# VectorE's small statistics between its large operations, the gate in the xn bank two slots later, the searches in other slots

## The diff under test

On VectorE the two groups of layer norm statistics swap places: those of x are taken at the start of the slot, those of t (now for the block of the slot before, ST2 = 9) near the end. The small operations are put singly or in pairs between the large ones. The searches move from slots 2 and 4 to slots 4 and 6. On GpSimd the scaling of the probabilities goes from the front of the slot to its end. The stages TN and TT come one slot later and GATE two; the gate's matmuls write into the bank of the transposes of xn (ps_x) in place of that of tn (ps_t). ScalarE's and SyncE's operations within a slot are reordered.

```diff
-XN, XT, QKV, SC, PT, PV, LN2, TN, TT, GATE = 1, 2, 3, 5, 6, 7, 8, 9, 10, 11
+XN, XT, QKV, SC, PT, PV, LN2, ST2, TN, TT, GATE = 1, 2, 3, 5, 6, 7, 8, 9, 10, 11, 13
...
         pool.wait_ge(nmr_ready, n - 1 + 1)
         if has(TN + 2):
             pool.wait_ge(t_turned, n - TN - 2 + 1)
-    if has(SC):
-        k = (u - SC) % 2
-        b = pr[k].rearrange("p (a m) -> p a m", m=32)
-        pool.wait_ge(rc_ready, n - SC + 1)
-        pool.tensor_tensor(b, b, rc[k][:, :].unsqueeze(2).to_broadcast([P, G, 32]), ALU.mult)\
-            .then_inc(p_normed, 1)
-    if has(TN):
+        pool.sem_inc(tn_begun, 1)
         t = xt[(u - TN) % 8]
         k = (u - TN) % 2
         i = (u - 1) % 2
...
         pool.wait_ge(xn_ready, n - XT + 1)
         pool.tensor_tensor(b, xin[(u - XT) % 4].rearrange("p (j c) -> p j c", j=J), bp_sb[:, :].unsqueeze(1).to_broadcast([P, J, C]), ALU.add)\
             .then_inc(xb_ready, 1)
-    ln1, ln2 = has(0), has(LN2)
+    ln1, ln2 = has(0), has(ST2)
     lo, hi = (0 if ln1 else 4), (8 if ln2 else 4)
     i = u % 2
     if ln1 or ln2:
...
         pool.wait_ge(var_ready, n + 1)
         if has(2):
             pool.wait_ge(xn_ready, n - 2 + 1)
-        if has(LN2 + 2):
-            pool.wait_ge(tn_ready, n - LN2 - 2 + 1)
+        if has(TN + 1):
+            pool.wait_ge(tn_ready, n - TN - 1 + 1)
         pool.tensor_tensor(rstd[i][:, lo:hi], vareps[i][:, lo:hi], minus_half[:, lo:hi], ALU.pow)\
             .then_inc(rstd_ready, 1)
+    if has(SC):
+        k = (u - SC) % 2
+        b = pr[k].rearrange("p (a m) -> p a m", m=32)
+        pool.wait_ge(rc_ready, n - SC + 1)
+        pool.tensor_tensor(b, b, rc[k][:, :].unsqueeze(2).to_broadcast([P, G, 32]), ALU.mult)\
+            .then_inc(p_normed, 1)
 slots(pool, step)
             @block.tensor
...
         pe.wait_ge(tnT_ready, n - GATE + 1)
+        if has(XT + 1):
+            pe.wait_ge(xnT_ready, n - XT - 1 + 1)
+        else:
+            pe.wait_ge(l_ready, n - GATE)
         for q in range(4):
             hf, eh = q // 2, q % 2
-            ins = pe.matmul(ps_t[32 * q:32 * q + 32, 0:256], gwT[:, 32 * eh:32 * eh + 32],
+            ins = pe.matmul(ps_x[32 * q:32 * q + 32, 0:256], gwT[:, 32 * eh:32 * eh + 32],
                             tnT[(u - GATE) % 2][:, 256 * hf:256 * hf + 256], start=True, stop=True)
         ins.then_inc(gate_done, 1)
     if has(SC):
...
     if has(XT):
         pe.wait_ge(xn_ready, n - XT + 1)
         after(pe, xnT_ready, n - XT)
+        if has(GATE):
+            pe.wait_ge(l_ready, n - GATE + 1)
         for j in range(J):
             ins = pe.transpose(ps_x[:, P * j:P * j + P], xn[(u - XT) % 2][:, P * j:P * j + P],
                                ident[:, :])
...
           .then_inc(q_done, 1)
     if has(TT):
         pe.wait_ge(tn_ready, n - TT + 1)
-        after(pe, l_ready, n - TT)
+        after(pe, tnT_ready, n - TT)
         for j in range(J):
             ins = pe.transpose(ps_t[:, P * j:P * j + P], tn[(u - TT) % 2][:, P * j:P * j + P],
                                ident[:, :])
...
 dve.wait_ge(consts_set, 4)
 def step(n, u, has, chunk):
+    i = u % 2
+    ln1, ln2 = has(0), has(ST2)
+    lo, hi = (0 if ln1 else 4), (8 if ln2 else 4)
+    r = raw[i]
+    if ln1:
+        after(dve, mean_ready, n - 1)
+        wait_uses(dve, x_loaded, n, u, 0, 4, 16)
+        for j in range(J):
+            ins = dve.bn_stats(r[:, j, :], xin[u % 4][:, C * j:C * j + C])
+        ins.then_inc(raw_x_ready, 1)
+    if ln1 or ln2:
+        after(dve, cvar_ready, n)
+        if ln1:
+            dve.wait_ge(raw_x_ready, n + 1)
+        if ln2:
+            dve.wait_ge(raw_t_ready, n - ST2 + 1)
+        dve.tensor_tensor(mdiff[:, lo:hi], r[:, lo:hi, 1], r[:, lo:hi, 4], ALU.subtract)\
+           .then_inc(mdiff_ready, 1)
     if has(LN2):
         dve.wait_ge(xb_ready, n - LN2 + 1)
...
             wait_uses(dve, pbd_moved, n, u, PT + 2, 2, 64)
             dve.wait_ge(pv_done, n - PT - 2 + 1)
         dve.transpose(pT[k], pr[k]).then_inc(pT_ready, 1)
+    if ln1 or ln2:
+        dve.tensor_tensor(csum[:, lo:hi], r[:, lo:hi, 2], r[:, lo:hi, 5], ALU.add)\
+           .then_inc(csum_ready, 1)
+    if ln1 or ln2:
+        dve.wait_ge(mdiff_ready, n + 1)
+        dve.scalar_tensor_tensor(out=mdiff2[:, lo:hi], in0=mdiff[:, lo:hi], scalar=C / 4.0,
+                                 in1=mdiff[:, lo:hi], op0=ALU.mult, op1=ALU.mult)\
+           .then_inc(mdiff2_ready, 1)
     if has(SC):
         k = (u - SC) % 2
         s16 = ps_s[:, :].rearrange("p (a m) -> p a m", m=32)
         dve.wait_ge(scored, n - SC + 1)
         dve.tensor_reduce(mx[k][:, :], s16, X, ALU.max).then_inc(mx_ready, 1)
+    if has(XN) or has(TN):
+        lo1, hi1 = (0 if has(XN) else 4), (8 if has(TN) else 4)
+        m = (u - 1) % 2
+        dve.wait_ge(rstd_ready, n - 1 + 1)
+        dve.wait_ge(mean_ready, n - 1 + 1)
+        if has(XN + 2):
+            dve.wait_ge(xn_ready, n - XN - 2 + 1)
+        if has(TN + 2):
+            dve.wait_ge(tn_ready, n - TN - 2 + 1)
+        dve.scalar_tensor_tensor(out=nmr[m][:, lo1:hi1], in0=mean2[m][:, lo1:hi1], scalar=-0.5,
+                                 in1=rstd[m][:, lo1:hi1], op0=ALU.mult, op1=ALU.mult)\
+           .then_inc(nmr_ready, 1)
+    if ln1 or ln2:
+        dve.wait_ge(csum_ready, n + 1)
+        dve.wait_ge(mdiff2_ready, n + 1)
+        after(dve, var_ready, n)
+        dve.tensor_tensor(cvar[:, lo:hi], mdiff2[:, lo:hi], csum[:, lo:hi], ALU.add)\
+           .then_inc(cvar_ready, 1)
+    if has(SC):
         dve.wait_ge(mx_ready, n - SC + 1)
         if has(SC + 2):
             dve.wait_ge(pT_ready, n - SC - 2 + 1)
         dve.tensor_tensor(pr[k].rearrange("p (a m) -> p a m", m=32), s16,
                           mx[k][:, :].unsqueeze(2).to_broadcast([P, G, 32]), ALU.subtract)\
            .then_inc(shifted, 1)
...
     if ln1 or ln2:
...
         dve.wait_ge(cvar_ready, n + 1)
         after(dve, rstd_ready, n - 1)
         dve.scalar_tensor_tensor(out=vareps[i][:, lo:hi], in0=cvar[:, lo:hi], scalar=1.0 / C,
                                  in1=eps8[:, lo:hi], op0=ALU.mult, op1=ALU.add)\
            .then_inc(var_ready, 1)
...
     if u == 4 and chunk is not None:
+        dve.wait_ge(l_ready, CH * chunk + CH)
+        dve.wait_ge(early_copied, chunk + 1)
+        dve.wait_ge(chunk_kept, chunk + 1)
+    if has(LN2):
+        after(dve, mean_ready, n)
+        dve.wait_ge(t_ready, n - LN2 + 1)
+        for j in range(J):
+            ins = dve.bn_stats(raw[1 - i][:, 4 + j, :], xt[(u - LN2) % 8][:, C * j:C * j + C])
+        ins.then_inc(raw_t_ready, 1)
+    if u == 6 and chunk is not None:
         dve.wait_ge(v8_ready, chunk + 1)
         dve.wait_ge(chunk_summed, 2 * chunk + 1)
...
         dve.wait_ge(base_ready, chunk + 1)
         dve.tensor_scalar(kept_of_chunk[:, bass.ds(KEPT * chunk + K8, K8)], i8[:, :], 2.0,
                           base[:, 0:1], ALU.mult, ALU.add).then_inc(chunk_kept, 1)
...
+    if u == 7 and chunk is not None:
         dve.wait_ge(chunk_kept, chunk + 2)
         dve.tensor_scalar(base[:, :], base[:, :], float(CH * BT), None, ALU.add)\
            .then_inc(base_ready, 1)
+    if u == 4 and chunk is not None:
+        dve.max(v8[:, :], logits[:, :]).then_inc(v8_ready, 1)
+    if has(SC):
+        dve.wait_ge(exp_done, n - SC + 1)
+        dve.tensor_reduce(sm[k][:, :], pr[k].rearrange("p (a m) -> p a m", m=32), X, ALU.add)\
+           .then_inc(sm_ready, 1)
+    if ln1 or ln2:
+        after(dve, nmr_ready, n - 1)
+        dve.tensor_tensor(mean2[i][:, lo:hi], r[:, lo:hi, 1], r[:, lo:hi, 4], ALU.add)\
+           .then_inc(mean_ready, 1)
+    if has(SC):
+        dve.wait_ge(sm_ready, n - SC + 1)
+        if has(SC + 2):
+            dve.wait_ge(p_normed, n - SC - 2 + 1)
+        dve.reciprocal(rc[k][:, :], sm[k][:, :]).then_inc(rc_ready, 1)
 slots(dve, step)
```

More of the change, by code:

```diff
@@ L146, in metaformer_layer @@
         gwT_ready = sem("gwT_ready")
-        raw_ready = sem("raw_ready")
+        raw_x_ready = sem("raw_x_ready")
+        raw_t_ready = sem("raw_t_ready")
+        mean_ready = sem("mean_ready")
         mdiff_ready = sem("mdiff_ready")
@@ L176, in metaformer_layer @@
         t_ready = sem("t_ready")
+        tn_begun = sem("tn_begun")
         tn_ready = sem("tn_ready")
@@ L201, in slots @@
                     step(CH * c + (2 * CH + u), u, lambda k: True, c)
-            for n in range(NBLK, NBLK + CH + 7):
+            for n in range(NBLK, NBLK + CH + 8):
                 step(n, n % CH, lambda k, n=n: 0 <= n - k < NBLK, n // CH - 2)
@@ L255, in step @@
                 def step(n, u, has, chunk):
[L256 to L260, removed]
                     if has(PT):
@@ L267, in step @@
                                          pT[i][32 * g:32 * g + 32, :]).then_inc(pbd_moved[i], 16)
+                    if has(-2):
+                        if has(2):
+                            sp.wait_ge(xb_ready, n - 2 + 1)
```

(105 more changed lines are left out.)

## What the kernel has to compute

```python
x = x + window_attention(layernorm(x, eps=1e-6))     # windows of 4x4 tokens, 4 heads, + b_proj
t = x.reshape(16, 128 * 128, 128)
n = layernorm(t, eps=1e-5)
logits = einsum('bsd,ed->bse', n, gate_w) + gate_b
probs = softmax(logits, axis=1)                      # over the tokens
vals, idx = top_k(probs.transpose(0, 2, 1), 8)       # per image and expert
pooled = sum of the 8 picked tokens of n, weighted with vals
h = gelu(pooled @ weight1 + bias1);  o = h @ weight2 + bias2      # one row per image and expert
t = t + scatter_add(o * vals, idx)
```

## Baseline

| what | before |
|---|---|
| time, median of 3 | 4188.85 us |
| the profiled execution: its time / its span | 4189.26 us / 4187.5 us |
| VectorE (DVE) busy | 3757.6 us, 90% of the span |
| TensorE (PE) matmuls busy | 3695.6 us, 88% |
| ScalarE (ACT) busy | 3122.1 us, 75% |
| GpSimd (POOL) busy | 3086.1 us, 74% |
| mean granted TensorE clock, share of full speed | 0.969 |

### Its profile

How to read it: one execution, slowest core, us unless ns; L and a number is a source line. 1 busy time by engine, 2 the same in 40 slices (tenths; PEclk the granted TensorE clock), 3 DMA queues, 4 the chain that set the end, 5 groups by cost and what they waited for, 6 DMA issues and landing times. The chain is left out here.

```text
span 4187.5 us, 155052 instructions
## 1 busy us (share of the span) xinstructions
PE 3695.6 (88%) x52175; PEld 2839.0 (68%) x52685; DVE 3757.6 (90%) x11819; ACT 3122.1 (75%) x6546; POOL 3086.1 (74%) x3746
## 2 busy tenths in 40 slices
PE   8999999999999999999999999999999999994171
PEld 5777777777777777777777777777777777773161
DVE  7999999999999999999999999999999999997795
ACT  6788878888788878887888788887888788874020
POOL 6777777777777777777777777777777777775617
PEclk9999999999999999999999999999999999997585
DMA  4555455544555455544554554545545455454161
GB/s 127 142 141 145 140 141 143 142 140 141 143 145 140 140 142 142 140 140 140 145 143 140 141 142 141 140 140 144 144 140 141 142 142 140 140 165 128 49 239 38
DMA packets 372003, 581.92 MB, mean 139 GB/s; under 512 B 88688, under 2 KB 91312, under 8 KB 371952
## 3 DMA queue, kind: packets, MB, share of 16 engines
q1 hardware_dynamic: 366576, 572.43, 48.1%
q0 software_dynamic: 4096, 8.32, 0.7%
q10 hardware_dynamic: 1280, 0.53, 0.0%
HBM read 173.05 MB, written 138.94 MB: 75 GB/s over the span
## 5 line engine op out<-in xcount | busy, mean ns | idle before, releaser
L320 POOL TENSOR_TENSOR arena_c<-arena_c,rc 128x512 f32<-128x512 f32 x512 | 536.5, 1048 | 903.9 <-DVE rc L622 900.5
L328 POOL TENSOR_SCALAR tn<-arena_a,rstd,nmr 128x128 f32<-128x128 f32 x2048 | 914.2, 457 | 6.7 <-DVE nmr L610 6.7
L352 POOL TENSOR_TENSOR rstd<-vareps,minus_half 128x8 f32<-128x8 f32 (+1 forms) x520 | 845.0, 1625 | 10.9 <-DVE vareps L661 8.9
L525 ACT ACTIVATE arena_b<-arena_d,nmr,rstd 128x128 f32<-128x128 f32 x2048 | 846.6, 503 | 1.5 <-DVE nmr L610 1.5
L340 POOL TENSOR_TENSOR arena_a<-arena_d,bp_sb 128x512 f32<-128x512 f32 x512 | 651.7, 1273 | 1.1 <-ACT arena_b L525 1.1
L486 ACT ACTIVATE arena_c<-arena_c 128x512 f32<-128x512 f32 x512 | 323.7, 632 | 429.2 <-DVE arena_c L590 423.3
L409 PE MATMUL bank<-arena_b,w_sb 128*128 128x512 f32 x1024 | 577.1, 645 | 0.7 <-ACT arena_b L497 0.7
L402 PE MATMUL bank<-arena_b,arena_c 128*32 128x128 f32 x16384 | 544.5, 274 | 13.4 <-DMA arena_b<-arena_c 13.2
L441 PE MATMUL bank<-wp_sb,oT 128*128 128x128 f32 x4096 | 541.3, 275 | 1.4 <-DVE arena_a L572 1.2
L388 PE MATMUL bank<-arena_a,arena_b 128*32 128x128 f32 x16384 | 542.0, 273 | 0.6
L434 PE MATMUL bank<-w_sb,arena_b 128*128 128x128 f32 x4096 | 541.4, 275 | 0.0
(11 more groups left out here) (126 smaller groups left out, 6832.1 us busy)
## 6 DMA issues: line engine op xcount, KB each, us to landing
arena_d<-in_x SPq DMA_DIRECT2D x512, 256.0 KB, 2.7
arena_a<-arena_b SPq DMA_DIRECT2D x2048, 64.0 KB, 2.0
arena_b<-arena_c SPq DMA_DIRECT2D x2048, 64.0 KB, 2.1
out<-arena_a SPq DMA_DIRECT2D x512, 256.0 KB, 2.8
w1r<-in_L_ffn_weight SPq DMA_DIRECT2D x64, 256.0 KB, 5.7
w2r<-in_L_ffn_weight SPq DMA_DIRECT2D x64, 256.0 KB, 5.0
arena_a<-out,toku POOLq DMA_INDIRECT x64, 2.5
out<-arena_a,put_u POOLq DMA_INDIRECT x64, 2.3
```

What stands on the lines that cost most here:

```text
L320: pool.tensor_tensor(b, b, rc[k][:, :].unsqueeze(2).to_broadcast([P, G, 32]), ALU.mult)\
L328: ins = pool.tensor_scalar(tn[k][:, C * j:C * j + C], t[:, C * j:C * j + C], rstd[i][:, 4 + j:5 + j], nmr[i][:, 4 + j:5 + j], ALU.mult, AL ...
L352: pool.tensor_tensor(rstd[i][:, lo:hi], vareps[i][:, lo:hi], minus_half[:, lo:hi], ALU.pow)\
L525: ins = nc.scalar.activation(xn[i][:, C * j:C * j + C], xin[(u - XN) % 4][:, C * j:C * j + C], ACT.Identity, bias=nmr[i][:, j:j + 1], scal ...
```

## Forecast, written ahead of the run

A longer VectorE-GpSimd loop was to bound ordinary slots: 2.9 us lost less 1.2 won per eight slots, net 1.7, times 64 chunks 110 us, giving 4300 us; range 4165 to 4350 in 8 cases of 10.

## Measured

Change in run time: +4.3%.

The changed kernel takes 4368.88 us (median of 4 runs, 4368.61 to 4368.93) against 4188.72 us before: ratio 1.043, 95% interval 1.0412 to 1.0448. It is slower, as forecast, but by 180 us where 111 were forecast, and outside the range of 4165 to 4350. The granted TensorE clock is the same, 0.969 of full speed on average.

A forecast was written before the change was run, and what follows sets the result against it.

The forecast's parts named there:

- the sign: Whole kernel: slower by over 0.2% with chance 0.74; faster by over 0.2% had 0.21.
- ordinary slots were a loop through VectorE and GpSimd: Slots without a search before the change: VectorE waits for GpSimd's rstd, GpSimd for the reciprocal; 6.91 us.
- The new loop: GpSimd's operations, then VectorE's transpose to nmr, and hand-overs: 7.40 us per ordinary slot, VectorE waiting before the transpose.
- GpSimd's four operations: GpSimd's share of the loop, read before the change from 1516.73 to 1522.39: 5.66 us.
- The two hand-overs: Passing between VectorE and GpSimd in the new loop: about 0.2 us together.
- The part on VectorE: Transpose 0.63 us to the start of mx, csum and mdiff2 about 0.16, mx and nmr about 0.75.
- The old ordinary slot: Slot before the change: GpSimd's 5.66 us plus about 1.25 back over VectorE, together 6.91 us.
- the loss per ordinary slot: Each slot without a search, six of eight: 7.40 us against 6.91, 0.49 us longer.
- The saving from spreading the small statistics: VectorE's mean to vareps, 1.38 us before, filled between large operations: about 0.6 us saved in each search slot.
- 2.9 lost and 1.2 won per chunk: Eight slots: six times 0.49 us lost, two times 0.6 us won in search slots, net 1.7 us lost.
- The strongest way to the other side: New loop closes sooner, VectorE never waits for the transpose, TensorE's 7.05 us slot paces: about 4020 us; no separate chance.
- TensorE doesn't set the pace: TensorE no longer waits for the gate's copy of tnT, but it does not pace the kernel.

## Afterwards

### Why the prediction had the sign right and the size wrong

The main cause of the measured +180 us: the change puts the scaling of the probabilities on GpSimd behind tn, xb and rstd, while nmr, VectorE's small product of mean and rstd that tn needs, stands behind the transpose on VectorE, as it did before. tn needs the slot's nmr, and the next slot's transpose needs the scaled probabilities. So each ordinary slot runs once round both engines, in 7.5 to 7.8 us against 6.9 to 7.0 before, while VectorE stands idle for 1.5 to 2.2 us ahead of six transposes in every eight, 762.8 us in all. With nmr alone moved ahead of the transpose the kernel took 4107.81 us, and with only the scaling and rstd swapped on GpSimd 4033.14 us, against 4368.88. With half of the scaling left out, 0.43 us a slot, it took 4165.64 us. With the scaling alone put back to the front of GpSimd's slot it took 5184.1 us in a single run: with VectorE's new order the other circle, from nmr to the reciprocal and back over the scaling, tn, xb and rstd, is longer still, 8.5 us and more. So it is the two new orders together that make the loss. GpSimd's new order with VectorE's old one was not run.

Point by point:

- That ordinary slots were a loop through VectorE and GpSimd already before the change, and that the new order closes a longer one with the wait ahead of the transpose: right. The wait, its place and its releaser are in the trace as forecast.
- The new loop, from one transpose over nmr and GpSimd's four operations to the next, was put at 7.40 us and measures 7.65 on average (7.52 to 7.81). This is the step that failed, by the size of two terms. The two hand-overs were allowed 0.2 us together and take 0.39 on average: 0.24 or 0.29 from nmr to tn, and from the scaling to the transpose 0.03 in some ordinary slots and 0.19 to 0.21 in the others. GpSimd's four operations, read as 5.66 us before the change, take 5.76 on average, with a pause of 0.08 to 0.16 us between tn and xb that the old slot did not have. The part on VectorE, put at 1.54 us, measures 1.51. The shortfall of 0.25 us in six slots of 62 chunks is some 93 us.
- The old ordinary slot was put at 6.91 us, from a single slot, and that was right: read at GpSimd's rstd, the six ordinary intervals of a chunk average 6.93. So the loss per ordinary slot is 0.72 us, not 0.49. The forecast is a difference of two loops of about 7 us, so an error of 3% in one of them is a third of the loss.
- The saving from spreading the small statistics was put at 0.6 us per slot. VectorE's busy time fell by 327.6 us over 512 slots, 0.64 each, and the two search intervals of a chunk became 1.28 us shorter where 1.2 were counted: right in size. Part of it is not the spreading of dependent operations but less blocking by GpSimd (last section): between 1000 and 2024 us mean2 fell from 0.44 to 0.16 us and vareps from 0.30 to 0.16, while mdiff rose from 0.16 to 0.30.
- In sum: forecast 2.9 lost and 1.2 won per chunk, measured 4.34 and 1.28. The miss is almost all in the new loop.
- The strongest way to the other side, TensorE setting the pace at about 7.05 us per slot and 4020 us in all, did not happen to the changed kernel. No row was given for the 7.05, but the number was close: with the scaling and rstd swapped on GpSimd, TensorE beats at 7.11 us, and the time is 4033.14 us.
- "TensorE doesn't set the pace": right for the changed kernel; by that beat of 7.11 us it has some 0.5 us to spare in each ordinary slot.

What was not tried: why the hand-over from the scaling to the transpose takes 0.03 us in some slots and 0.19 in others, where the pause between tn and xb comes from, and what each other part of the change (the gate's bank, the orders on ScalarE and SyncE) is worth by itself.

### What to carry to other kernels

When operations are reordered on two engines, write down every circle that leads from one slot into the next (here transpose, mx, nmr, tn, xb, rstd, scaling, transpose) and add up its operations and hand-overs: where the longest circle is longer than the work of every single engine, it sets the slot, whatever the busy shares say, and moving one small operation out of it can be worth more than all the work saved. Two engines that each wait for the other in the table of waits are the mark of such a circle. Read the period at an operation that lies on the circle: at any other, waits move from one slot's interval into another's. Take each hand-over from the trace: two that were 0.2 us too short together were the larger part of this miss.

### What the runs showed of the hardware that was not expected

While GpSimd runs xb or the scaling, a small VectorE operation with two inputs in SBUF waits, inside its own record, until that instruction has ended. In the kernel with the scaling and rstd swapped on GpSimd, the statistics' 8-element mean2 (mean in the rows), 0.16 us elsewhere, shows 1.24 and 0.90 us, each time ending 0.02 us behind GpSimd's xb:

```profile
1524.19 1.27 POOL L335 TENSOR_TENSOR arena_a<-arena_d,bp_sb 128x512 f32<-128x512 f32 x1 [0.16 <-POOL tn L323]
1524.24 1.24 DVE L699 TENSOR_TENSOR mean<-raw 128x8 f32<-128x8 f32 x1
...
1530.89 1.27 POOL L335 TENSOR_TENSOR arena_a<-arena_d,bp_sb 128x512 f32<-128x512 f32 x1
1531.28 0.90 DVE L699 TENSOR_TENSOR mean<-raw 128x8 f32<-128x8 f32 x1
```

The 0.49 us of mean before the change is of this kind as well: in the timeline it runs from 1517.32 to 1517.81, and GpSimd's scaling ends at 1517.78. The prediction took the whole chain of small operations as VectorE's own work. The Trainium skill, "SBUF — State Buffer", section "Who interferes with whom", says that a VectorE instruction with two SBUF inputs contends with a GpSimd instruction that reads SBUF, and that the port pair the two share is an exclusive lock, for which the order of issue decides. The rows beside xb and the scaling agree, and so do the large VectorE operations with at most one SBUF input: the sum takes 0.69 us beside xb (at 1537.79 us in the same kernel) and 0.68 with GpSimd idle (at 1515.60 us before the change). The rows beside rstd do not agree. It reads SBUF too, and csum, which has two SBUF inputs, starts and ends while it runs, in 0.12 us:

```profile
1526.74 1.65 POOL L354 TENSOR_TENSOR rstd<-vareps,minus_half 128x8 f32<-128x8 f32 x1
...
1527.95 0.12 DVE L616 TENSOR_TENSOR csum<-raw 128x8 f32<-128x8 f32 x1
```

So the wait is shown for xb and the scaling, not for every GpSimd instruction. It was read from the traces and not tested by a run of its own.

It also fits the 75 us between the two ways to cut the circle. With nmr moved, the small operations meet GpSimd's more often (mean durations between 1000 and 2024 us, after the change and with nmr moved):

```profile
L646 DVE TENSOR_TENSOR cvar<-mdiff,csum 128x8 f32<-128x8 f32 x131 | 20.8, 159 | 0.0
L658 DVE SCALAR_TENSOR_TENSOR vareps<-cvar,eps 128x8 f32<-128x8 f32 x131 | 20.5, 156 | 0.0
```

```profile
L646 DVE TENSOR_TENSOR cvar<-mdiff,csum 128x8 f32<-128x8 f32 x140 | 79.3, 566 | 0.0
L658 DVE SCALAR_TENSOR_TENSOR vareps<-cvar,eps 128x8 f32<-128x8 f32 x141 | 63.4, 450 | 0.0
```

These two alone cost VectorE 0.70 us more per slot there, and VectorE is busy for 983 of 1000 us in the steady part, waits of this kind counted as busy.

The second point is TensorE's clock. With the scaling at the front of GpSimd's slot TensorE has to wait in most slots (383 waits ahead of the PV matmuls, 465.3 us), and its granted clock between 1000 and 2000 us is 0.93, where it is 1.00 in the kernels before and after. Behind a wait of 1.71 us the two matmuls of L416 took 1.93 us, at a granted clock of 0.52 between 1520.80 and 1524.20 us. They took 1.13 us in the slot after, which had no such wait, at 1.00:

```profile
1520.83 1.46 PEld L409 LDWEIGHTS bank<-arena_b,arena_c 128*32 128x32 f32 x32 [1.71 <-DMA arena_b<-arena_c]
...
1522.67 1.93 PE L416 MATMUL bank<-arena_b,w_sb 128*128 128x512 f32 x2
...
1530.59 1.13 PE L416 MATMUL bank<-arena_b,w_sb 128*128 128x512 f32 x2
```

A mean of 0.93 is a mixture of the two levels, 2.4 GHz for most of the time and 1.2 GHz behind some of these waits.
